# Gated cross-attention with a top-2 expert layer: adds ordered by overlapping token stretches instead of by expert

### What is the reference?

```python
def _L0_xattn_ref(text, features, Wq, bq, Wk, bk):
    Q = jnp.einsum('btx,dx->btd', text, Wq) + bq
    K = jnp.einsum('bpx,dx->bpd', features, Wk) + bk
    scale = 1.0 / jnp.sqrt(jnp.asarray(K.shape[-1], K.dtype))
    scores = jnp.einsum('btd,bpd->btp', Q, K) * scale
    attn = jax.nn.softmax(scores, axis=-1)
    return jnp.einsum('btp,bpd->btd', attn, features)
...
def _L0_ffn_ref(x, W_gate, b_gate, W_e, b_e):        # E=8 experts, TOP_K=2, D=H=512
    logits = x @ W_gate + b_gate
    _, top_idx = jax.lax.top_k(logits, TOP_K)
    y_all = jax.nn.relu(jnp.einsum('bsd,edh->bseh', x, W_e) + b_e)
    y = jnp.take_along_axis(y_all, top_idx[..., None], axis=2)
    return y.mean(axis=2)
x = x + jnp.tanh(g_xattn[0]) * _L0_xattn_ref(_layernorm(x, axis=-1), ctx_4096, ...)   # x, ctx: 32 x 64 x 512
x = x + jnp.tanh(g_ffn[0]) * _L0_ffn_ref(_layernorm(x, axis=-1), ...)
```

### What was edited?

Running counts of tokens per expert are kept for every group (`cum_ps`), where before only the total was taken. From them each block gets the first and the last group that its 128 rows come from. A block now waits for one of the three blocks before it only if the experts differ and the two stretches of groups overlap. The list computation moves from one partition with all blocks in a row to one block per partition; four small matmuls (`spread`) bring the results back to one partition, and `orders` copies them out and works out the waits. In the early part `orders` stands behind the masks of group 5; in the late part it stands behind block 9's split, three blocks later in TensorE's stream than the counts.

```diff
-CONSTS = 4 + BU - 1
+CONSTS = 5 + BU - 1
+LB = BLOCKS - EARLY
...
-        iota_b = sb("iota_b", [1, BLOCKS], fp32)
+        iota_p = sb("iota_p", [P, 1], fp32)
+        cap_base = sb("cap_base", [P, GROUPS * E], fp32)
...
-        other = sb("other", [1, BU - 1, BLOCKS], fp32)
-
+        blk = sb("blk", [1, 3, BU - 1 + BLOCKS], fp32)
+        meets = sb("meets", [1, 3, BU - 1, BLOCKS - EARLY], fp32)
         added_base = sb("added_base", [1, BU - 1, BU * (BLOCKS // BU + 2)], fp32)
...
+        skipped = sb("skipped", [P, 1], fp32)
+        marks = sb("marks", [P, GROUPS * E], fp32)
+        below = sb("below", [P, 2, GROUPS * E], bf16)
+        last_of = sb("last_of", [P, 1], fp32)
+        bounds = sb("bounds", [P, 2], fp32)
+        listed = sb("listed", [P, 4], fp32)
...
-        cnt_full_ps = mb[:, 96:96 + E]
-        cnt_ps = mb[0:1, 96:96 + E]
+        cum_ps = mb[:, 128:128 + GROUPS * E]
+        list_ps = [t[0:1, 256:256 + 4 * LB].rearrange("p (q b) -> p q b", q=4) for t in (mb, tp[1])]
...
@@ -396,7 +405,7 @@
             def clear(b, u):
                 before = min(b, BU - 1) if isinstance(b, int) else BU - 1
-                need = [sp.value_load(added_need[0:1, d - 1, ds(b, 1)], min_val=16, max_val=16 * BLOCKS)
+                need = [sp.value_load(added_need[0:1, BU - 1 - d, ds(b, 1)], min_val=16, max_val=16 * BLOCKS)
                         for d in range(1, before + 1)]
                 for d in range(before, 0, -1):
                     sp.wait_ge(added[(u - d) % BU], need[d - 1])
@@ -581,6 +590,7 @@
...
@@ -754,26 +763,28 @@
             def lists(part):
-                r0, b0, b1, late = (0, 0, EARLY, 0) if part == 0 else (14, EARLY, BLOCKS, 1)
-                nb = b1 - b0
-                b_shape = [1, nb, E]
+                r0, late = (0, 0) if part == 0 else (17, 1)
+                spans = GROUPS if late else AHEAD
+                cnt = cum_ps[:, (spans - 1) * E:spans * E]
                 dve.wait_ge(count_done, part + 1)
-                nc.vector.tensor_scalar(count_i[:, :], cnt_ps, float((P - 1) * late), None,
+                nc.vector.tensor_scalar(count_i[:, :], cnt, float((P - 1) * late), None,
                                         ALU.add).then_inc(route_step, 1)
+                nc.vector.scalar_tensor_tensor(marks[:, 0:spans * E], cum_ps[:, 0:spans * E], 1.0 / P,
+                                               cap_base[:, 0:spans * E], ALU.mult, ALU.add).then_inc(route_step, 1)
                 if late:
-                    nc.vector.tensor_tensor(end_row[:, :], cnt_ps, first_f[:, :], ALU.add).then_inc(ends_known, 1)
+                    nc.vector.tensor_tensor(end_row[:, :], cnt[0:1, :], first_f[:, :], ALU.add).then_inc(ends_known, 1)
                 after(r0 + 1)
                 nc.vector.tensor_scalar(nblk_i[:, :], count_i[:, :], P.bit_length() - 1, None,
                                         ALU.arith_shift_right).then_inc(route_step, 1)
-                after(r0 + 2)
+                after(r0 + 3)
                 nc.vector.tensor_copy(nblk[:, :], nblk_i[:, :]).then_inc(route_step, 1)
-                after(r0 + 3)
+                after(r0 + 4)
                 if late:
                     nc.vector.tensor_tensor(nblk[:, :], nblk[:, :], early[:, 0:E], ALU.subtract).then_inc(route_step, 1)
-                    after(r0 + 4)
-                r1 = r0 + 3 + late
-                nc.vector.tensor_tensor_scan(blk_end[:, :], ones8[0:1, :], nblk[:, :], 0.0, ALU.mult,
+                    after(r0 + 5)
+                r1 = r0 + 4 + late
+                nc.vector.tensor_tensor_scan(blk_end[:, :], ones8[:, :], nblk[:, :], 0.0, ALU.mult,
                                              ALU.add).then_inc(route_step, 1)
                 nc.vector.tensor_scalar(stride[:, :], nblk[:, :], -1.0, float(CPE), ALU.mult,
                                         ALU.add).then_inc(route_step, 1)
...
@@ -785,38 +796,64 @@
                     after(r1 + 3)
                     nc.vector.tensor_tensor(stride[:, :], stride2[:, :], early[:, 0:E],
                                             ALU.subtract).then_inc(route_step, 1)
+                    after(r1 + 4)
                 r2 = r1 + 2 + 2 * late
-                nc.vector.tensor_tensor(past[:, 0:nb, :], iota_b[:, 0:nb, None].to_broadcast(b_shape),
-                                        blk_end[:, None, :].to_broadcast(b_shape), ALU.is_ge).then_inc(route_step, 1)
-                after(r2 + 1)
-                nc.vector.tensor_tensor(skip[:, 0:nb, :], past[:, 0:nb, :], stride[:, None, :].to_broadcast(b_shape),
-                                        ALU.mult).then_inc(route_step, 1)
-                nc.vector.tensor_reduce(n_past[:, b0:b1], past[:, 0:nb, :], AX.X, ALU.add).then_inc(route_step, 1)
-                after(r2 + 3)
-                nc.vector.tensor_scalar(expert_of[:, b0:b1], n_past[:, b0:b1], float(E - 1), None,
-                                        ALU.min).then_inc(lists_known, 1)
-                nc.vector.tensor_reduce(skipped[:, 0:nb], skip[:, 0:nb, :], AX.X, ALU.add).then_inc(route_step, 1)
-                nc.vector.tensor_scalar(column0[:, 0:nb], iota_b[:, 0:nb], early[:, 0:1], None,
-                                        ALU.add).then_inc(route_step, 1)
+                nc.vector.tensor_scalar(past[:, :], blk_end[:, :], iota_p[:, 0:1], None, ALU.is_le, ALU.add,
+                                        accum_out=n_past[:, :]).then_inc(route_step, 1)
+                nc.vector.scalar_tensor_tensor(skip[:, :], blk_end[:, :], iota_p[:, 0:1], stride[:, :], ALU.is_le, ALU.mult,
+                                               accum_out=skipped[:, :]).then_inc(route_step, 1)
+                after(r2 + 2)
+                nc.vector.tensor_scalar(listed[:, 0:1], n_past[:, :], float(E - 1), None,
+                                        ALU.min).then_inc(route_step, 1)
+                nc.vector.scalar_tensor_tensor(listed[:, 3:4], skipped[:, :], early[:, 0:1], iota_p[:, :], ALU.add,
+                                               ALU.add).then_inc(route_step, 1)
+                after(r2 + 4)
+                nc.vector.tensor_scalar(last_of[:, :], listed[:, 3:4], (P - 1.0) / P, None, ALU.add).then_inc(route_step, 1)
+                nc.vector.tensor_scalar(below[:, 0, 0:spans * E], marks[:, 0:spans * E], listed[:, 3:4], None, ALU.is_le,
+                                        ALU.add, accum_out=bounds[:, 0:1]).then_inc(route_step, 1)
                 after(r2 + 5)
-                nc.vector.tensor_tensor(column_of[:, b0:b1], column0[:, 0:nb], skipped[:, 0:nb],
-                                        ALU.add).then_inc(lists_known, 1)
-
-            def others(b0, b1):
-
-                for d in range(1, BU):
-                    b = max(b0, d)
-                    nc.vector.tensor_tensor(other[:, d - 1, b:b1], expert_of[:, b:b1],
-                                            expert_of[:, b - d:b1 - d], ALU.not_equal).then_inc(other_done, 1)
-                dve.wait_ge(other_done, (BU - 1) * (1 + (b0 == EARLY)))
+                nc.vector.tensor_scalar(below[:, 1, 0:spans * E], marks[:, 0:spans * E], last_of[:, 0:1], None, ALU.is_le,
+                                        ALU.add, accum_out=bounds[:, 1:2]).then_inc(route_step, 1)
+                after(r2 + 7)
+                nc.vector.scalar_tensor_tensor(listed[:, 1:3], listed[:, 0:1].to_broadcast([P, 2]), -float(spans),
+                                               bounds[:, :], ALU.mult, ALU.add).then_inc(list_ready, 1)
+
+            def orders(part):
+
+                b0, b1 = (0, EARLY) if part == 0 else (EARLY, BLOCKS)
+                nb = b1 - b0
+                dve.wait_ge(spread_done, part + 1)
+                nc.vector.tensor_copy(expert_of[:, b0:b1], list_ps[part][:, 0, 0:nb]).then_inc(lists_known, 1)
+                nc.vector.tensor_copy(column_of[:, b0:b1], list_ps[part][:, 3, 0:nb]).then_inc(lists_known, 1)
+                nc.vector.tensor_copy(blk[:, :, BU - 1 + b0:BU - 1 + b1], list_ps[part][:, 0:3, 0:nb]).then_inc(list_read, 1)
+                dve.wait_ge(list_read, part + 1)
+
+                shape = [1, BU - 1, nb]
+
+                def own(q):
+                    return blk[:, q, None, BU - 1 + b0:BU - 1 + b1].to_broadcast(shape)
+
+                def former(q):
+                    a = blk[:, q, b0:b1]
+                    return bass.AP(a.tensor, a.offset, [a.ap[0], [1, BU - 1], [1, nb]])
+
+                m = [meets[:, k, :, 0:nb] for k in range(3)]
+                nc.vector.tensor_tensor(m[0], own(0), former(0), ALU.not_equal).then_inc(meets_done, 1)
+                nc.vector.tensor_tensor(m[1], own(1), former(2), ALU.is_le).then_inc(meets_done, 1)
+                nc.vector.tensor_tensor(m[2], former(1), own(2), ALU.is_le).then_inc(meets_done, 1)
+                dve.wait_ge(meets_done, 5 * part + 3)
+                nc.vector.tensor_tensor(m[0], m[0], m[1], ALU.mult).then_inc(meets_done, 1)
```

(77 more changed lines are left out.)

### Where does the old version spend its time?

How to read it: one execution, slowest core, us unless ns; L and a number is a source line. 1 busy time by engine, 2 the same in 40 slices (tenths; PEclk the granted TensorE clock), 3 DMA queues, 4 the chain that set the end, 5 groups by cost and what they waited for, 6 DMA issues and landing times.

```text
span 333.4 us, 6405 instructions
## 1 busy us (share of the span) xinstructions
PE 277.1 (83%) x1658; PEld 225.4 (68%) x1659; DVE 189.8 (57%) x512; ACT 109.3 (33%) x261; POOL 156.5 (47%) x156
## 2 busy tenths in 40 slices
PE   3999899988989898987989970998878889889900
PEld 1449887978888797876778850786766667668700
DVE  1047186798978887974686840464444445545510
ACT  1043675838383747431231200121111211211100
POOL 3026273659585767723064721333334354353550
PEclk9999899999999999997999996799999999999965
DMA  6999802749485750749576996677777877797881
GB/s 215 331 346 388 266 4 70 246 114 333 166 279 192 250 221 32 244 127 342 206 163 164 220 225 157 161 133 141 132 126 128 152 106 154 148 138 145 100 105 19
DMA packets 30469, 59.95 MB, mean 180 GB/s; under 512 B 4912, under 2 KB 4912, under 8 KB 30256
## 3 DMA queue, kind: packets, MB, share of 16 engines
q0 software_dynamic: 8304, 20.06, 30.9%
q1 hardware_dynamic: 17104, 30.45, 28.4%
q10 hardware_dynamic: 5040, 9.20, 10.7%
HBM read 36.75 MB, written 28.45 MB: 196 GB/s over the span
## 4 chain that ended last, share of the span: by engine, by line
PE 37%; DMA 27%; issue 9%; DVE 8%; SPq 7%; POOL 3%; DVEq 2%; ACT 2%; ACTq 1%; POOLq 0%
DMA out_rows<-y_sb,add_at 25%; PE gb L1123 5%; PE gb L1125 5%; PE gb L1124 5%; PE sc L1221 4%; SPq L399 4%; PE mb L1185 4%; PE tp L1117 3%; PE sc L1232 3%; PE gb L1132 3%; PE sc L1132 2%; POOL out_rows L1075 2%; DVEq L703 2%; SPq L412 1%; SPq L413 1%
## 5 line engine op out<-in xcount | busy, mean ns | idle before, releaser
L1075 POOL DMA_INDIRECT out_rows<-y_sb,add_at x39 | 61.4, 1574 | 84.3 <-ACT add_at L542 52.2
L990 POOL TENSOR_TENSOR we_lo<-we_raw,we_hi 128x512 fp32r<-128x512 f32 x32 | 40.9, 1291 | 9.4 <-ACT we_hi L434 8.8
L1123 PE MATMUL gb<-we_hi,xT_hi 128*128 x88 | 37.6, 427 | 8.6 <-DVE xT_lo L904 8.1
L904 DVE TENSOR_TENSOR xT_lo<-tp,xT_hi 128x512 fp32r<-128x512 f32 x39 | 26.8, 686 | 30.2 <-ACT xT_hi L535 29.5
L535 ACT CAST xT_hi<-tp 128x512 fp32r<-128x512 f32 x39 | 22.9, 588 | 63.9 <-PE tp L1117 34.2
L1123 PE MATMUL sc<-we_hi,xT_hi 128*128 x68 | 29.1, 428 | 15.5 <-DVE xT_lo L904 15.1
L1123 PE MATMUL gb<-aT_hi,m_hi 128*128 128x256 f32 x128 | 38.2, 298 | 1.0 <-ACT gT L461 1.0
L1045 POOL DMA_INDIRECT rows_dram<-h_sb,place x32 | 33.3, 1041 | 8.9 <-issue 6.3
L1125 PE MATMUL gb<-aT_hi,m_lo 128*128 128x256 f32 x128 | 36.9, 288 | 0.0
L1124 PE MATMUL gb<-aT_lo,m_hi 128*128 128x256 f32 x128 | 36.8, 288 | 0.0
L995 POOL TENSOR_TENSOR rstd<-ve,half_neg 128x2 f32<-128x2 f32 x16 | 13.8, 862 | 47.4 <-DVE ve L612 25.1
(11 more groups left out here) (158 smaller groups left out, 575.7 us busy)
## 6 DMA issues: line engine op xcount, KB each, us to landing
rows<-rows_dram ACTq DMA_DIRECT2D x35, 256.5 KB, 2.8
we_raw<-in_L_ffn_W_e SPq DMA_DIRECT2D x8, 1024.0 KB, 9.2
x_sb<-in_x SPq DMA_DIRECT2D x8, 512.0 KB, 6.5
c_sb<-in_ctx SPq DMA_DIRECT2D x8, 512.0 KB, 5.3
out_rows<-x_sb SPq DMA_DIRECT2D x8, 512.0 KB
rows_dram<-rows_dram SPq DMA_DIRECT2D x8, 256.5 KB, 3.6
rows_dram<-in_x SPq DMA_DIRECT2D x1, 2048.0 KB, 17.0
be_sb<-in_L_ffn_b_e SPq DMA_DIRECT2D x1, 2048.0 KB, 11.1
```

Source lines behind the costliest of these rows:

```text
L904: nc.vector.tensor_tensor(xT_lo[:, u % XU], tbv[u % XU], xT_hi[:, u % XU].bitcast(fp32), ALU.subtract).then_inc(xT_lo_done, 1)
L990: nc.gpsimd.tensor_tensor(we_lo[:, ds(n, 1), :], we_raw[:, ds(n, 1), :], we_hi[:, ds(n, 1), :].bitcast(fp32), ALU.subtract).then_inc(w_lo_ ...
L1075: pool.indirect_dma_start(out=into, out_offset=bass.IndirectOffsetOnAxis(ap=add_at[:, u:u + 1], axis=0), in_=y_sb[:, u, :], in_offset=None ...
L1123: nc.tensor.matmul(dst, k_hi(k), rhs_hi(k), start=(k == 0), stop=False)
```

### What were the times without the change?

| | |
|---|---|
| time before, median of 3 runs | 333.82 us (332.52 to 335.05) |
| profiled execution, its own time | 335.19 us |
| span in the profile | 333.4 us |
| mean granted TensorE clock | 0.952 |
| TensorE matmul busy | 277.1 us, 83% |
| VectorE busy | 189.8 us, 57% |
| GpSimd busy | 156.5 us, 47% |
| ScalarE busy | 109.3 us, 33% |
| share of the last-ending chain in DMA of adds to `out_rows` | 25% |

### What did the forecast say?

The prediction took waits between experts' adds, backing up into TensorE, as the bound. Late adds 5, padding stall 1, list work -0.7: about 5.5 us gained, so 328.3 us, range 322 to 334.

### What happened to the run time?

Faster: a run takes 4.1% less time than it did.

The changed kernel takes 320.57 us, median of 4 runs (319.63 to 321.05); the kernel before took 334.44 us beside it (332.52 to 335.13). The ratio is 0.9591, with a 95% interval of 0.9542 to 0.9639: faster by 13.9 us. The profiled execution took 321.05 us, its span is 319.2 us.

What follows compares the result with a forecast made beforehand.

Steps and rivals of the forecast that it cites:

- The mechanism: Expert blocks' adds: each expert's first add waits for the previous expert's last to land, backing up into TensorE through four buffers.
- its terms 5, 1 and -0.7: Gains in us: 5 from the late adds, about 1 from the padding stall, minus 0.7 for the new list work.
- the pace of the 27 late adds: Adds from 225.41 on: at 3.4 us each, the last starts at about 317 instead of 321.99, minus 5 us.
- the DMA share taken as a brake: DMA engines: at 0.80 before, near 0.9 at full pace, with each add slower; no separate size given.
- the lag at the end: After TensorE's last product: a shorter lag of the adds counted within the 5 us, not as its own term.
- The slow clock: TensorE behind the 11.2 us stall: slow clock stays, the first matmul taking 0.79 us against 0.48.
- at most 13.5 us: TensorE's 29 blocks from 209.02 to 316.2: most to be had, 107.2 us minus 29 times 3.23; not all expected.
- the waits of the early blocks 8 to 11: Early part: these waits probably stay, since blocks of neighbouring experts often share a group near the boundary; no size given.
- The stall of the padding: TensorE's 11.2 us stall, from padding started only after block 5's clear: earlier adds may shorten it by about 1 us.
- The cost of the list work: Four matmuls and a TensorE wait in group 6, and later first row loads: about 0.5 to 1 us lost.

### Why was the prediction right in its direction and wrong in its size?

The main cause: before the change a late block's add waited for the landing of another expert's adds, and this chain, not TensorE, set the pace of the last 27 blocks (the late ones). The new code with the old rule everywhere took 332.67 us, no less than the kernel before beside it (332.01); the overlap rule for the late blocks alone took it to 321.88 us, and with the old rule for those blocks alone it was back at 329.71 us. Taking 25 us of matmuls out of the late blocks of the kernel before moved it by 1 us (329.83 to 328.75, one run each), and the stretch from block 10's product to the last add took 110.8 us with them out, 110.3 us in the new code with the old rule and 113.0 us in the kernel before.

- **The mechanism was right.** The forecast said that the waits between experts back up into TensorE, which needs 3.23 us a block and took 3.70. After the change its blocks follow each other every 3.24 us in the late stage, with TensorE busy for 39.00 of 39 us.
- **The size was wrong: 5.5 us forecast (its terms 5, 1 and -0.7 add up to 5.3), 13.9 measured.** The step that failed is the pace of the 27 late adds. It was put at 3.4 us each, 91.8 us in all against 96.6 us before, because the DMA engines would be near 0.9 busy and each add slower. Measured, from block 11's add to block 38's: 84.45 us (223.44 to 307.89), 3.13 us each. This one term was put at 5 us and is worth 12.1 us. Of the 7.3 us between 91.8 and 84.45, 4.3 lie between 3.4 us an add and TensorE's own 3.24, and 3.0 between that and 3.13.
- **First half of the error: the DMA share taken as a brake.** The share did go to 0.91, as forecast, but an add still landed after 5.0 us in the median, as before. Loads of rows took longer, 3.6 us in the median instead of 2.8 by the table of DMA issues, but in the late stage they are issued 5.4 to 8.3 us ahead of their transposes, which hides this; and this lead grew, from 5.7 us at block 27 (258.00 to 263.74) to 8.2 us at block 36, so the DMA engines kept ahead of TensorE. With one product term less in the late blocks the changed kernel ran a block in 2.7 us at a share of 0.95, with two waits for loads (2.0 and 0.9 us): there was still room at 0.91. The Trainium skill, Perfetto Trace Analysis, section Identifying the Most-Contended Engine, advises judging DMA by the use of HBM bandwidth and not by occupancy, since 16 engines make occupancy misleading; the trace agrees that occupancy misled here: at 0.91 and 164 GB/s TensorE has no wait for a load.
- **Second half: the lag at the end was folded into the pace.** Before, the last add started 5.8 us behind TensorE's last low-part matmul, because adds held back by waits were still queued and came every 2.2 to 2.8 us. After, it is 2.7 us, the bare way through bias, gain and issue. That is 3.1 us beside the 9.0 us by which TensorE's own stretch of 29 blocks shrank (107.2 to 98.2). The forecast called it "within" its 5 us; it is a term of its own. The adds' pace can be faster than TensorE's while a backlog is worked off, so the mean of 3.13 lies below 3.24.
- **The slow clock was rightly kept.** The forecast had at most 13.5 us in those 29 blocks, if each took 3.23 us, and said that the slow matmuls behind the stall stay. Measured are 9.0 us. After the stall TensorE is busy without a break up to 223 us, but with 66 matmuls in 16 us, at 16 to a block 3.9 us each, at a mean granted clock of 0.79 in 205 to 223 us; from 223 to 261 us it is idle for 1.7 us.
- **How many waits would stay.** The forecast kept the waits of the early blocks 8 to 11 and expected overlaps near the boundaries. In the trace blocks 8 and 10 still wait (5.4 and 5.2 us of idle time), and of the late ones blocks 14 and 16 (5.2 and 4.3 us). The first adds of the later experts, at blocks 18, 21, 24, 27 and 31, start after less than 3 us of idle time, where there were 4.3 us and more ahead of them.
- **The stall of the padding**, TensorE's wait ahead of block 10, shrank by 3.0 us (11.20 to 8.24) where 1 was forecast, but TensorE arrived 1.0 us later, so block 10 came 2.0 us earlier. In the trace of before, SyncE reads three wait values after block 3's add has landed, at 189.6, and issues the first pad at 192.89, 3.3 us later. After, it had read them ahead, and from the landing at 190.2 to the pad at 191.09 pass 0.9 us. The stall itself follows the rule for the early blocks: it was 8.1 to 8.4 us in three kernels with the overlap rule there and 9.1 to 11.2 us in four with the old one. That block 10 comes earlier by it isn't shown: all five kernels with the new code resumed between 207.03 and 207.96, whichever rule the early blocks had, and the kernel before with fewer late matmuls, which is the same code up to there, at 205.16. So the 2.0 us may be the scatter of single executions.
- **The cost of the list work** was put at 0.5 to 1 us; the new code with the old rule took 0.7% longer than the kernel before, 2.3 us, with an interval from 0.9 to 3.6 us (0.7 us by the medians). In the trace of the changed kernel TensorE waits 0.89 us for the lists' copy in group 6, and the first add starts 0.8 us later than before (169.26 against 168.49), though over all kernels with the new code it starts between 167.0 and 169.9. The rest isn't located.

The wait can't simply be dropped. The Trainium skill, DMA: Bandwidth & Descriptors, section Rules for kernel authors, says that an accumulating DMA reads its destination and writes it later with nothing held in between, so that another write landing there is lost. No run here tried it. It is why a narrower test of who shares rows is the lever, and why blocks 14 and 16 keep theirs.

### What carries over to other kernels?

When dependent transfers hold back a stage, compare three things there: the chain's pace (here 8.1 us for a pair of adds), the compute engine's own (3.24 us a block where it doesn't wait), and how far the last transfer lags behind the last product. Removing the dependency gives at most the first difference over the blocks (here 9.0 of 13.5 us, with two waits and a stretch of slow clock left) and the lag on top (3.1 us), as separate terms. A DMA share of 0.8 to 0.9 was no reason here to discount the gain: look whether a wait for a plain load shows on the path; and before tuning the compute of such a stage, see that it sets the pace: a third of the product's matmuls was worth 1 us here.

### What did the runs show of the hardware?

- The DMA share gave no bound on the pace of the work: it was 0.80 at about 3.8 us a block (181 matmuls at 16 a block, transposes included, in 43 us), 0.91 at 3.24 us, 0.95 at 2.7 us, with 145, 164 and 175 GB/s. Dividing through at 0.91 had given a bound of 2.95 us a block, which was passed.
- Neither did the indirect adds slow down at the higher share: 5.0 us from issue to landing in the median of all 39 adds in both kernels, and 4.9 before and 5.0 after among the late ones, while the plain row loads went from 2.8 to 3.6 us.
- With fewer matmuls in the late blocks of the kernel before, TensorE was busy for 27.85 of 38 us in 223 to 261 us and its mean granted clock there was 0.87; with all of them it was busy for 33.12 of 38 us, and the clock was 1.00.
